# Four indirect gathers under way in place of two in the second mixture-of-experts block

### What does this kernel compute?

```python
x = x + 0.5 * ffn(layernorm(x), ...)
x = x + attention(layernorm(x), ...)
x = x + 0.5 * ffn(layernorm(x), ...)

def ffn(x, ...):                                   # N = 4096 tokens of 128
    gates = softmax(xf @ router_w)                 # 14 routed experts
    top_v, top_i = top_k(gates, 2)
    masked = zeros_like(gates).at[arange(N)[:, None], top_i].set(top_v)
    masked = masked / (masked.sum(-1, keepdims=True) + EPS)
    routed = vmap(expert)(rms_w, w1, w2)           # silu(rmsnorm(x) @ W1) @ W2, hidden size 256
    shared = vmap(expert)(rms_w_s, w1_s, w2_s).sum(0)   # 2 shared experts
    return einsum('end,ne->nd', routed, masked) + shared
```

### What was edited?

The indirect DMAs count on four semaphores in turn. Before a DMA is issued, GpSimd waits for the one that lies a given number of DMAs back: two for all scatters and for the first block's gathers, as before, and four for the second block's gathers. VectorE and the loads of sorted_x, which wait for whole runs of these DMAs, wait on four semaphores in place of two.

```diff
-MOVE_SEMS = 2
+MOVE_SEMS = 4
+SCATTERS_UNDER_WAY, GATHERS_UNDER_WAY = 2, (2, 4)
...
                         n = MOVES * SCATTERS[GROUPS * f + r] + TOP_K * t + k
-                        if n >= MOVE_SEMS:
-                            pool.wait_ge(s_moved[n % MOVE_SEMS], 16 * (n // MOVE_SEMS))
+                        if n >= SCATTERS_UNDER_WAY:
+                            former = n - SCATTERS_UNDER_WAY
+                            pool.wait_ge(s_moved[former % MOVE_SEMS], 16 * (former // MOVE_SEMS + 1))
...
                         n = MOVES * GATHERS[GROUPS * f + r] + TOP_K * t + k
-                        pool.wait_ge(s_moved[n % MOVE_SEMS], 16 * (n // MOVE_SEMS))
+                        former = n - GATHERS_UNDER_WAY[f]
+                        pool.wait_ge(s_moved[former % MOVE_SEMS], 16 * (former // MOVE_SEMS + 1))
```

### What does the profiler show before the change?

The page is one execution under the profiler, slowest core; times in us unless marked ns, Lnnn a source line. Parts: engine busy times, 40 slices in busy tenths (PEclk is TensorE's granted clock), DMA queues, the critical chain, the costliest instruction groups (busy, mean ns, idle before and its releaser), DMA issues.

```text
span 1246.6 us, 22026 instructions
## 1 busy us (share of the span) xinstructions
PE 981.7 (79%) x6961; PEld 591.8 (47%) x6961; DVE 773.0 (62%) x1851; ACT 497.2 (40%) x817; POOL 370.8 (30%) x423
## 2 busy tenths in 40 slices
PE   3635289977879899989999899998989625399981
PEld 3523279865432344434444334443434514398851
DVE  6526156755686778767787777877752525166753
ACT  1111045542014556545655456554565101165530
POOL 5671701544520140102200022002012553603564
PEclk9676679998656999999999899997999678599996
DMA  9310134526302032300413003130000011144532
GB/s 322 112 51 18 63 94 123 157 72 159 74 19 42 2 97 52 78 5 2 108 41 79 4 30 80 40 79 3 3 3 1 26 51 32 58 126 132 162 81 61
DMA packets 84265, 85.41 MB, mean 69 GB/s; under 512 B 11732, under 2 KB 73444, under 8 KB 81700
## 3 DMA queue, kind: packets, MB, share of 16 engines
q1 hardware_dynamic: 50950, 55.28, 16.9%
q0 software_dynamic: 8192, 16.79, 4.9%
q10 hardware_dynamic: 25024, 12.06, 3.3%
HBM read 52.48 MB, written 37.45 MB: 72 GB/s over the span
## 4 chain that ended last, share of the span: by engine, by line
PE 43%; issue 19%; DMA 15%; DVE 12%; another core or an unknown queue 3%; DVEq 3%; POOL 2%; ACT 2%; POOLq 1%; ACTq 0%; SPq 0%
PE banks L1631 9%; PE banks L1601 9%; DMA region_c<-sorted_y,pos 7%; PE banks L1614 7%; PE banks L1543 4%; PE banks L1530 3%; DMA region_b<-sorted_y,pos 3%; DVE nmax L1239 3%; DMA region_a<-sorted_y,pos 3%; PE banks L1604 2%; PE banks L1469 2%; DVE work L1109 2%; PE banks L1617 1%; ACT work L906 1%
## 5 line engine op out<-in xcount | busy, mean ns | idle before, releaser
L906 ACT ACTIVATE work<-banks 128x1024 f32<-128x1024 f32 (+3 forms) x384 | 297.9, 812 | 270.6 <-PE banks L1617 197.2
L1239 DVE TENSOR_REDUCE nmax<-banks 128x1 f32<-128x512 f32 (+3 forms) x432 | 275.2, 667 | 78.8 <-PE banks L1601 39.6
L1601 PE MATMUL banks<-ks,qs 75*128 75x512 bf16 (+3 forms) x576 | 188.2, 357 | 38.5 <-DVE nmax L1239 21.6
L1109 DVE SCALAR_TENSOR_TENSOR work<-work,banks 128x512 f32<-128x512 f32 x156 | 106.8, 686 | 149.3 <-issue 75.9
L1631 PE MATMUL banks<-work,vaug 128*9 128x512 f32 (+3 forms) x1536 | 168.6, 512 | 0.0
L1614 PE MATMUL banks<-qs,ks 78*128 78x512 bf16 (+3 forms) x576 | 161.0, 342 | 3.9 <-ACT work L906 2.9
L686 POOL DMA_INDIRECT sorted_x<-region_b,pos x128 | 124.5, 972 | 104.2 <-DVEq L1089 62.7
L1239 DVE TENSOR_REDUCE nmax_late_keys<-banks 128x1 f32<-128x384 f32 (+3 forms) x176 | 111.5, 642 | 63.4 <-PE banks L1604 57.3
L1543 PE MATMUL banks<-region_c,work 128*128 128x128 f32 x736 | 107.1, 292 | 53.6 <-issue 34.8
L1601 PEld LDWEIGHTS banks<-ks,qs 75*128 75x128 bf16 x576 | 56.8, 101 | 190.6 <-DVE nmax L1239 88.3
L1469 PE MATMUL banks<-w,work 128*128 128x128 f32 x512 | 79.2, 308 | 75.2 <-remote 32.4
(11 more groups left out here) (168 smaller groups left out, 1231.8 us busy)
## 6 DMA issues: line engine op xcount, KB each, us to landing
xld<-sorted_x SPq DMA_DIRECT2D x92, 128.0 KB
sorted_y<-ysb ACTq DMA_DIRECT2D x92, 128.0 KB
qs<-q_scr SPq DMA_DIRECT2D x36, 192.0 KB
ks<-k_scr SPq DMA_DIRECT2D x36, 192.0 KB
q_scr<-qp SPq DMA_DIRECT2D x20, 256.0 KB
k_scr<-kp SPq DMA_DIRECT2D x12, 256.0 KB
region_c<-q_scr SPq DMA_DIRECT2D x12, 192.0 KB
region_c<-k_scr SPq DMA_DIRECT2D x12, 192.0 KB
```

What stands on the lines that cost most here:

```text
L906: nc.scalar.activation(pT[s % 2][pair][:, :, 0:w], ps_s[pair][:, :, 0:w], ACT.Exp).then_inc(s_e, 1)
L1109: nc.vector.scalar_tensor_tensor(uu[slot], th[slot], 1.0, ps_h[slot], ALU.add, ALU.mult).then_inc(o.u, 1)
L1239: nc.vector.tensor_reduce(dst, ps_1[n % 2][:, 0:len(pieces) * w].rearrange("p (h j) -> p h j", j=w), axis=AXX, op=ALU.max, negate=True).th ...
L1601: last = mm(dst, qs[g][0:PASS1_ROWS, h, it * P:(it + 1) * P], ks[g][0:PASS1_ROWS, h, j0:j0 + w], start=True, stop=not diagonal)
```

### How long did it take before?

| | us |
|---|---|
| median of 3 runs (lowest, highest) | 1254.17 (1247.69, 1255.9) |
| the profiled execution | 1248.69 |
| its span | 1246.6 |
| busy: TensorE matmuls | 981.7 (79%) |
| busy: VectorE | 773.0 (62%) |
| busy: ScalarE | 497.2 (40%) |
| busy: GpSimd | 370.8 (30%) |
| busy TensorE, 1220 to 1235 us | 0.76 of 15 |
| busy GpSimd, 1220 to 1235 us | 9.85 of 15 |

### Did it help?

The kernel now needs 4.1% more time.

| | before | after |
|---|---|---|
| median of 10 runs each (lowest, highest), us | 1256.71 (1235.69, 1260.25) | 1296.7 (1289.01, 1301.97) |
| ratio after / before, 95% interval | | 1.0407 [1.0343, 1.0472] |
| span of the profiled execution, us | 1246.6 | 1297.5 |

All ratios here are of those executions alone that lie within 1.5% of the fastest of their kernel, which are three of the ten before (1245.85 us on average) and all ten after (1296.62 us); the medians in the table stand at 1.032.

A forecast was written before the change was run, and what follows sets the result against it. GpSimd's indirect gathers were taken to set the order of work at the end: 1254.2 - 7.6 = 1246.6 us, taken as 1245 because the profiled execution stood at 1248.7; range 1238 to 1253 us.

The forecast's parts named there:

- the 31 steps: Last 32 gathers, from first start to last start: 46.36 us before, forecast 31 x 1.25 = 38.8 us, 7.6 us less.
- The 12.8 us of waits: GpSimd's 24 waits for the last but one DMA in the last 32 gathers, forecast to vanish.
- a few longer gaps and gathers that were said to remain: Among the last 32 gathers: a few longer gaps and gathers of 1.0 to 1.2 us, forecast to remain.
- Four under way leave a gather the time it needs: Second block's gathers: each has about 5 us to land and needs 2.7, so the wait should vanish.
- Shortening the waits in the first 32 gathers buys nothing at the end: They end at 1189.27 and GpSimd then waits for the store anyway; part of 17.5 us of waits goes.
- VectorE has nothing left at the end but the additions of the gathered rows: Kernel's end: VectorE waits 18.0 us in three waits for gathers; last additions begin 2.68 us after the last gather began.
- The strongest way to a slower end: First-half gathers share DMA engines with pair loads and stores; 10 us delay, about 1257 us; over 1% slower: chance 0.04.

### Why was the prediction wrong?

The kernel took 1296.7 us, 1.0407 times the time before [1.0343, 1.0472], where 1245 us (1238 to 1253) had been predicted.

**The main cause.** With the waits gone, GpSimd issues the second block's indirect gathers with only 0.30 us between them, and while it does, the semaphore increments of TensorE, by which it tells the other engines that a product is done, are counted up to 32 us after the product's end in the profile. ScalarE, VectorE and, through them, TensorE itself then stand still: in the last 31 of the 40 us in which the first 32 gathers were issued, TensorE was busy 7.08 us, where it was busy 35.54 of 39 us beside the same gathers before. The pairs of experts beside those gathers lost 36.9 us (89.6 in place of 52.7 us from the first gather to the last store of expert rows), and the shared experts' units beside the last 32 lost 18.3 us net (72.4 in place of 54.1 us). Two tiny operations on GpSimd after each gather, with four still allowed under way, took all of it back: 1243.41 us against 1248.74 us of the kernel before on the same chip (ratio 0.9955 [0.9913, 0.9997]).

Step by step:

- *The time from one of the last 32 gathers to the next falls from 1.50 to 1.25 us, and the 31 steps take 38.8 us, 7.6 us less.* Right: 1225.17 to 1264.00 is 38.8 us, with 0.30 us between any two. The reasons given for it did not add up to this. The 12.8 us of waits, less 0.30 us of issue in each of the 24, hold only 5.6 us; the other 2 us lay in a few longer gaps and gathers that were said to remain, and these went as well.
- *Four under way leave a gather the time it needs.* Right, and more than that: a gather lands about 2.25 us after its start and not 2.7, and 1.8 are under way on average. With a wait for the third last in place of the fourth last the gathers went out at the same pace, and the kernel took 1307.39 us against 1268.52 before.
- *Shortening the waits in the first 32 gathers buys nothing at the end.* This is the step that failed worst. It looked only at when GpSimd is done, and held the engines beside it for unaffected. The last store of expert rows, which the last 32 gathers wait for, came at 1222.12 in place of 1188.65 us.
- *VectorE has nothing left at the end but the additions of the gathered rows.* True only as long as the shared experts' units keep their pace. They fell behind: ScalarE's tanh of a hidden product that TensorE had done by 1236.72 us ran at 1257.57 us. After the last gather had been issued at 1264.00 us, TensorE still had products to do until 1287 us. So the 7.6 us that the gathers saved were not on the path that sets the end.
- *The strongest way to a slower end: dense gathers crowd the DMA engines, the expert pairs lose 10 us, 1257 us, with a chance of 0.04 for anything over 1% slower.* The place was right, the mechanism and the size were not. The DMA engines had less to do (busy share 0.24, before 0.55), and with four under way for the last 32 gathers alone, where no pair is loaded or stored, that stretch still took 72.9 us. The pairs lost 36.9 us and not 10, and the last stretch, where nothing was feared, 18.3 us.
- The number of semaphores costs nothing: with four semaphores and two under way the kernel took 1258.34 us against 1268.52 (ratio 0.9939 [0.9899, 0.9979]).

**It stood in the profile before.** The first block's scatters, which carry the token rows into expert order, wait for the last but one, but most of them find it landed, and so are issued 0.30 us apart. Beside them ScalarE waited in vain for TensorE already in the kernel before the change. GpSimd (L686, a scatter) and ScalarE (L792, the tanh) in its timeline:

```profile
85.68 0.96 POOL L686 DMA_INDIRECT sorted_x<-region_b,pos  x1 [0.30 <-issue]
86.95 0.96 POOL L686 DMA_INDIRECT sorted_x<-region_b,pos  x1 [0.31 <-issue]
88.21 0.96 POOL L686 DMA_INDIRECT sorted_x<-region_b,pos  x1 [0.30 <-issue]
```

```profile
68.70 0.60 ACT L792 ACTIVATE work<-banks 128x512 f32<-128x512 f32 x1 [2.82 <-remote]
...
88.31 0.60 ACT L792 ACTIVATE work<-banks 128x512 f32<-128x512 f32 x1 [18.73 <-remote]
96.16 1.08 ACT L792 ACTIVATE work<-banks 128x512 f32<-128x512 f32 x2 [7.25 <-remote]
```

```profile
  PE banks L1452: 109.4, 40
  remote: 61.6, 6
```

The last fence is what ended the idle time before that line of ScalarE over the whole run: 61.6 us in only six waits for a releaser that the profile cannot name ("remote"). The page's group list also showed TensorE's products (L1469) waiting longest for "remote" (32.4 us). The prediction did not use these rows, which lay in other stages.

Here VectorE was held up too, which the gathers did not do. Its work of 77.08 had ended at 77.77 but is counted at 84.78, 7.0 us late, and only then does TensorE go on:

```profile
77.08 0.69 DVE L1109 SCALAR_TENSOR_TENSOR work<-work,banks 128x512 f32<-128x512 f32 x1 [0.52 <-issue]
```

```profile
84.83 2.08 PE L1469 MATMUL banks<-w,work 128*128 128x128 f32 x8 [13.23 <-remote]
```

VectorE's own short steps (the search for the chosen experts, L1022 and L1025) start 0.06 to 0.08 us apart at 69.5 us, and 0.7 to 1.4 us apart from 78 to 88 us, while the scatters go out every 1.27 us.

On reading them, the Trainium skill (Perfetto Trace Analysis, "Tensor Engine Instruction (MATMUL, LD_WEIGHTS)") says that the end of a matmul in the profile is an estimate, and that the semaphore update follows once the results are written, and then has yet to spread to all engines. The traces agree, and show how long this can become: 0.01 us when the last gather is long issued (a hidden product's end at 1278.69, its increment at 1278.70), and 31.7 us for the one that ended at 1238.47. The Trainium skill (Perfetto Trace Analysis, "DMA Instruction — SWDGE (GPSIMD)") also says that a GpSimd DMA's window in the profile is the making of its descriptors and not the moving of data. Here too: a gather's window is 0.95 us, and its landing is recorded 2.25 us after its start.

**What stays open.** Where in the chip the increments are held is not shown; the records give only when they are counted. As the ends of matmuls in the profile are modelled, it is not shown either whether the results themselves were there long before. The runs tell that time between gathers is what counts, since work on GpSimd does as well as waiting. Whether it is the gap after a gather's issue, the period, or the number really under way (an estimate, from 2.25 us to landing over the period: 1.8 at 1.25 us, 1.5 at 1.5 us), these runs do not separate, as all changed together. Why VectorE was held up beside the scatters and not beside the gathers is open as well.

### What carries over to other kernels?

A wait that an engine makes can be what lets others run. Before taking one away, ask of every engine that works beside it whether it keeps its pace when that one issues without a break. Here indirect DMAs from GpSimd every 1.25 us stopped nearly everything that waits for TensorE, and at a mean of 1.5 us and more TensorE's increments were at most 5 us late. In a profile, look at waits whose releaser is "remote" or unnamed on a single core: compare the time at which the producer ended with the time at which the consumer began, and see what GpSimd did in between; if these waits are long, spread the gathers out or place them where TensorE has nothing to hand over.

### What did the runs show of the hardware that had not been expected?

- TensorE's semaphore increments can be counted much later than its matmuls end: up to 31.7 us while GpSimd issued indirect gathers 0.30 us apart. They keep their order, and all that are still held back at the end are counted within 0.2 us (1270.16 to 1270.33) some 5 us after the last issue (1264.94). Beside the gathers those of VectorE were not held back (work done at 1242.14, counted at 1242.14); beside the first block's scatters in the kernel before one was (done at 77.77, counted at 84.78). Beside the gathers ScalarE's work was taken up 0.1 us after its end (tanh to 1241.35, VectorE's start at 1241.45).
- It builds up over the first gathers. The first started at 1225.17; the increment of a product that ended at 1229.58 was counted at 1229.60, that of 1231.33 at 1232.93, and that of 1234.97 at 1240.72.
- It depends on the pace, but not sharply. Periods of 1.25 to 1.37 us cost 33 to 37 us between the first gather and the last store. With the period at 1.61 us the cost was 2 us (54.3 against 52.7 us), at 1.69 us 3 us (56.1), and at 1.63 us, in another run, 13 us (65.3).
- One 128x1 operation on GpSimd between two gathers costs only about 0.1 us of period (1.25 to 1.34 us), as it takes the place of the 0.30 us between two issues.
- TensorE, busy 5.64 of the 9 us from 1132 to 1141 us, was granted 0.50 of its clock (1.2 GHz) from 1141 us on, through the standstill and until 1182 us. It had the same half clock from 1243 to 1278 us: eight products at 1272.46 took 2.08 us where they took 1.05 us at 1234.81.
